# Centring a residual's target rows on VectorE instead of Pool, with loads in another order

### What is the reference?

```python
h  = relu(layernorm(x))
hs = layer_norm(h, ln1) * mask
ht = layer_norm(h_target, ln1) * mask      # (t - mean) * rsqrt(var + eps) * scale + bias
q, k, v = ht @ Wq + bq, hs @ Wk + bk, hs @ Wv + bv
probs = softmax(where(adj != 0, q k^T / sqrt(32), -1e30))      # per head
ht = ht + mask * ((probs @ v) @ Wo + bo)   # the residual: ht is the normalised target
ht = layer_norm(ht, ln2) * mask
out = x + ht + gelu(ht @ W1) @ W2
```

### What does the change do?

Pool's `residual` is gone. VectorE subtracts the mean and multiplies by the scale row in one pass (`centre`, at the start of `middle`); the reciprocal root, which already holds the node mask, multiplies in the residual sum, in the place where the mask multiplied the attention part. Pool's normalisations of the context begin one step earlier (13 instead of 14, and the third inside the loop). The loads of `x` for group 0 and of the target rows for group 1 are issued ahead of the last reciprocals' store, the last context store and the last context load.

```diff
--- before.py
+++ after.py
@@ -230,8 +230,7 @@
         s_r2 = sem("rstd_ready")
         s_relu = sem("relu_done")
         s_xn = sem("normalised")
-        s_cen = sem("residual_normalised")
-        s_res = sem("residual_scaled")
+        s_cen = sem("target_centred_and_scaled")
         s_tp = sem("rows_transposed")
         s_tc = sem("transposes_shifted")
         s_prj = sem("projected")
@@ -609,24 +608,25 @@
             store(i, 2)
 
 
+            def load_target(g):
+
+                sp.wait_ge(s_h2, GB * g)
+                sp.dma_start(htin[:], rows(h_target, g)).then_inc(s_htin, 16)
+
+            sp.wait_ge(s_mx, NPAIR * PCH)
+            sp.dma_start(xres, rows(x, 0)).then_inc(s_xr, 16)
+            load_target(1)
             store_reciprocals(TRIPS - 1, 1)
             store(TRIPS, -1)
             for r in range(2):
                 sp.wait_ge(s_cst[r], 16 * (NPAIR * DC // 2))
             load_context(NG - 1)
-            def load_target(g):
-
-                sp.wait_ge(s_h2, GB * g)
-                sp.dma_start(htin[:], rows(h_target, g)).then_inc(s_htin, 16)
-
+            sp.wait_ge(s_dst, 16 * NPAIR)
+            spread_reciprocals(NG - 1)
             for g in range(NG):
                 if g >= 1:
                     sp.wait_ge(s_out, 16 * g)
-                sp.dma_start(xres, rows(x, g)).then_inc(s_xr, 16)
-                if g == 0:
-                    load_target(1)
-                    sp.wait_ge(s_dst, 16 * NPAIR)
-                    spread_reciprocals(NG - 1)
+                    sp.dma_start(xres, rows(x, g)).then_inc(s_xr, 16)
                 if g + 2 < NG:
                     load_target(g + 2)
                 if g + 1 < NG:
@@ -679,19 +679,6 @@
                 small(pool.tensor_tensor(mean_r[:, k, :], mv_h[:, k, :, 0], rstd_h[:, k, :], ALU.mult))
                 pool.tensor_scalar(nbias_h[:, k, :], mean_r[:, k, :], -1.0, None, ALU.mult).then_inc(s_r2, 1)
 
-            def residual(g, js=range(GB)):
-
-
-                k = TARGETS[g]
-                pool.wait_ge(s_w1, 16)
-                pool.wait_ge(s_htin, 16 * (g + 1))
-                for j in js:
-                    pool.tensor_scalar(htin[:, j, :], htin[:, j, :], mv_h[:, k, j, 0:1], rstd_h[:, k, j:j + 1],
-                                       ALU.subtract, ALU.mult).then_inc(s_cen, 1)
-                for j in js:
-                    pool.wait_ge(s_cen, GB * g + j + 1)
-                    pool.tensor_tensor(htin[:, j, :], htin[:, j, :], s1_row[:], ALU.mult).then_inc(s_res, 1)
-
             def convert(b, k, s, count):
 
                 w = 2 * N // PIECES
@@ -701,7 +688,7 @@
                 pool.tensor_scalar(a, a.bitcast(I32), 0.0, NEG, ALU.is_equal, ALU.mult).then_inc(s_m, 1)
 
             WPIECES, SPLITS, SPLIT_FROM = 8, 4, 4
-            RESIDUAL_FROM, NORM_FROM = 12, 14
+            NORM_FROM = 13
 
             def normalise(g):
 
@@ -778,18 +765,13 @@
                         for n in range(SPLITS * (j - SPLIT_FROM), SPLITS * (j - SPLIT_FROM + 1)):
                             if n < 4 * WPIECES:
                                 split_weights(n // (2 * WPIECES), n // WPIECES % 2, n % WPIECES)
-                    if last and p == 1 and j >= RESIDUAL_FROM:
-                        if j < NORM_FROM:
-                            n = 2 * (j - RESIDUAL_FROM)
-                            residual(0, (n, n + 1))
-                        else:
-                            normalise(j - NORM_FROM)
+                    if last and p == 1 and j >= NORM_FROM:
+                        normalise(j - NORM_FROM)
 
             body(0, False)
             for i in range(1, TRIPS - 1):
                 body(i, False)
             body(TRIPS - 1, True)
-            normalise(NG - 2)
 
 
             def norm3(g):
@@ -823,14 +805,11 @@
                                        ALU.subtract).then_inc(s_glp, 1)
 
             norm3(0)
-            residual(1)
             for g in range(NG):
                 gelu_low(g)
                 add_x(g)
                 if g + 1 < NG:
                     norm3(g + 1)
-                if g + 2 < NG:
-                    residual(g + 2)
                 if g == 0:
                     normalise(NG - 1)
 
@@ -1209,9 +1188,19 @@
                 for w in range(BU):
                     step(i, w, False, False)
 
+            def centre(g):
+
+
+                if g == 0:
+                    dve.wait_ge(s_w1, 16)
+                dve.wait_ge(s_htin, 16 * (g + 1))
+                for j in range(GB):
+                    dve.scalar_tensor_tensor(htin[:, j, :], htin[:, j, :], mv_h[:, TARGETS[g], j, 0:1], s1_row[:],
+                                             ALU.subtract, ALU.mult).then_inc(s_cen, 1)
+
             def middle(g):
 
-
+                centre(g)
                 for j in range(GB):
 
                     dve.wait_ge(s_wo, GB * g + 2 * (j // 2) + 2)
@@ -1225,10 +1214,10 @@
                 gelu_low(g - 1, 1)
                 for j in range(GB):
                     dve.wait_ge(s_h1, GB * g + j + 1)
-                    tb = g * GB + j
-                    dve.wait_ge(s_res, tb + 1)
-                    dve.scalar_tensor_tensor(hid[:, j, :], hid[:, j, :], nmaskf[:, tb:tb + 1], htin[:, j, :],
-                                             ALU.mult, ALU.add).then_inc(s_h2, 1)
+                    dve.wait_ge(s_cen, GB * g + j + 1)
+
+                    dve.scalar_tensor_tensor(hid[:, j, :], htin[:, j, :], rstd_h[:, TARGETS[g], j:j + 1],
+                                             hid[:, j, :], ALU.mult, ALU.add).then_inc(s_h2, 1)
                 if g == 0:
                     copy_full(TRIPS, -1, 4)
                     denominators(TRIPS, -1)
```

### What does the profiler show before the change?

One profiled execution on the slowest core, in us unless ns is written; L12 is line 12 of the kernel. 1 busy time (PEld: TensorE's weight loads), 2 busy tenths in 40 slices (PEclk: granted clock), 3 DMA queues, 4 the chain that ended last, 5 costly groups with the idle time before them and its releaser, 6 DMA issues.

```text
span 685.3 us, 14939 instructions
## 1 busy us (share of the span) xinstructions
PE 655.8 (96%) x5625; PEld 505.1 (74%) x5625; DVE 549.5 (80%) x1020; ACT 526.7 (77%) x802; POOL 291.8 (43%) x420
## 2 busy tenths in 40 slices
PE   5999999999999999999999999999999986699998
PEld 4564777777777777777777777777777765589887
DVE  6997888898888889888888888888888861855732
ACT  3665899989998899999899989998999845133541
POOL 3584064036106503620550362055036932958512
PEclk9999999999999999999999999999999999699999
DMA  9978800600240060015006001500532014120110
GB/s 311 335 186 240 274 8 9 186 10 1 89 113 1 10 185 9 2 54 148 2 9 185 10 2 23 172 9 9 198 106 63 6 37 131 32 64 29 62 62 32
DMA packets 55600, 58.45 MB, mean 85 GB/s; under 512 B 19533, under 2 KB 46954, under 8 KB 53354
## 3 DMA queue, kind: packets, MB, share of 16 engines
q1 hardware_dynamic: 55530, 57.50, 29.0%
HBM read 42.74 MB, written 8.46 MB: 75 GB/s over the span
## 4 chain that ended last, share of the span: by engine, by line
PE 87%; DVE 4%; POOL 3%; DMA 3%; issue 1%; ACT 1%; SPq 1%; DVEq 0%; POOLq 0%
PE score L1396 17%; PE pv L1429 17%; PE trB L1417 12%; PE trC L1417 12%; PE trA L1417 10%; PE score L1526 2%; PE score L1347 1%; PE trC L1550 1%; PE trC L1551 1%; PE trC L1552 1%; DMA htin<-in_L_gnn_h_target 1%; PE pv L1550 1%; POOL htin L689 1%; PE pv L1551 1%; PE pv L1552 1%
## 5 line engine op out<-in xcount | busy, mean ns | idle before, releaser
L1154 DVE CUSTOM_DVE_ANT_0 prob<-score,mask 128x1024 f32<-128x1024 f32 x256 | 302.4, 1218 | 24.0 <-PE score L1396 20.5
L903 ACT ACTIVATE prob<-prob,minrow 128x2048 f32<-128x2048 f32 x128 | 256.2, 2002 | 5.3 <-POOL minrow L768 3.1
L1396 PE MATMUL score<-kst,qst 128*128 128x512 f32 x512 | 183.0, 439 | 0.5 <-DMA qst<-parts_scr 0.5
L768 POOL TENSOR_SCALAR minrow<-minhalf 128x1 f32<-128x1 f32 x128 | 37.0, 289 | 293.5 <-DVE minhalf L1154 256.0
L701 POOL TENSOR_SCALAR mask<-mask 128x256 f32<-128x256 int32 x112 | 120.8, 1079 | 8.9
L1429 PE MATMUL pv<-probT,vals 128*32 128x256 f32 x2048 | 123.8, 382 | 0.0
L1417 PE MATMUL trB<-ident,prob 128*128 128x128 f32 x704 | 107.7, 276 | 2.5 <-ACT probT L918 1.1
L1417 PE MATMUL trC<-ident,prob 128*128 128x128 f32 x704 | 107.0, 274 | 1.8 <-DVE probT L1132 1.5
L1417 PEld LDWEIGHTS trB<-ident,prob 128*128 128x128 f32 x704 | 82.5, 141 | 28.9 <-ACT prob L903 9.1
L1417 PEld LDWEIGHTS trC<-ident,prob 128*128 128x128 f32 x704 | 83.0, 140 | 21.9 <-ACT prob L903 6.2
L1417 PE MATMUL trA<-ident,prob 128*128 128x128 f32 x640 | 96.9, 274 | 0.1
(11 more groups left out here) (155 smaller groups left out, 843.1 us busy)
## 6 DMA issues: line engine op xcount, KB each, us to landing
mask<-in_adj SPq DMA_DIRECT2D x8, 2048.0 KB, 9.5
qst<-parts_scr SPq DMA_DIRECT2D x28, 256.0 KB, 10.0
kst<-qst SPq DMA_DIRECT2D x48, 128.0 KB, 2.5
parts_scr<-mask SPq DMA_DIRECT2D x6, 512.0 KB, 5.7
ctx_scr<-csum SPq DMA_DIRECT2D x16, 128.0 KB, 2.0
mask<-in_L_gnn_W SPq DMA_DIRECT2D x2, 1024.0 KB, 6.3
htin<-in_L_gnn_h_target SPq DMA_DIRECT2D x4, 512.0 KB, 5.8
mask<-in_x SPq DMA_DIRECT2D x4, 512.0 KB, 3.8
```

What stands on the lines that cost most here:

```text
L768: pool.tensor_scalar(minrow[:, t % (MR // 2):t % (MR // 2) + 1], minhalf[:, 2 * t % MR:2 * t % MR + 1], minhalf[:, (2 * t + 1) % MR:(2 * t ...
L903: act.activation(a, a, ACT.Exp, bias=minrow[:, t % (MR // 2):t % (MR // 2) + 1], scale=-1.0, accum_out=denrow[:, p % 2, c, h:h + 1]).then_ ...
L1154: dve.tensor_tensor_reduce(out=prob[:, PLACE[t % PR], half * CH:(half + 1) * CH], in0=score[n % 2][:], in1=mask[:, p % 2, c, half * CH:(ha ...
L1396: mm = pe.matmul(score[n % 2][:, k * GT:(k + 1) * GT], qst[:, p % 2, h, c * P:(c + 1) * P], kst[:, h, at:at + GT], start=True, stop=True)
```

### What were the times without the change?

| | |
|---|---|
| median of 3 runs | 687.31 us |
| the profiled execution | 687.07 us, span 685.3 us |
| TensorE matmul busy | 655.8 us (96%) |
| VectorE busy | 549.5 us (80%) |
| ScalarE busy | 526.7 us (77%) |
| Pool busy | 291.8 us (43%) |
| granted TensorE clock, mean | 0.99 |

### What was expected?

The prediction took TensorE to bound the kernel up to the last score, with the late target load holding the chain in the first feed-forward group. It summed 687.3 - 15.6 - 1.0 + 0.5 = 671.2 us, 669 to 675 in 8 of 10 cases.

### What happened to the run time?

The kernel now needs 2.3% less time.

| | before | after |
|---|---|---|
| median | 687.35 us (4 runs) | 671.38 us (4 runs) |
| the profiled execution | 687.07 us, span 685.3 us | 671.25 us, span 669.5 us |
| TensorE matmul busy | 655.8 us (96%) | 651.3 us (97%) |
| VectorE busy | 549.5 us | 554.1 us |
| Pool busy | 291.8 us | 258.2 us |

The ratio is 0.9767, 95% interval 0.9748 to 0.9786. One of the four executions after ran at a mean granted clock of 0.658 and took 934.49 us; the ratio leaves it out, and the other three took 671.19 to 671.50 us (median 671.25).

The account below looks back on a forecast made before the run.

Parts of the forecast that it names:

- The ceiling from a like stretch: Group 0, first feed-forward matmul to third output projection: 39.3 us against 23.7 us a group later, so 15.6 us removable.
- The pass on VectorE hidden in later groups: VectorE's one added pass per group (such a pass took 1.67 us) fits its waits of 1.30 and about 1 us.
- The new wait in group 0: VectorE just in time for group 0's third feed-forward product, up to 1 us of new waiting; 0.5 us in the sum.
- The gain ahead of group 0: At the loop's end, exp waited 1.29 us for Pool's row minimum behind residual work; about 1 us comes back.
- The load itself: The load of the second group's target rows follows the first residual sum, near 556 us, and lands near 563.
- The sum: Whole kernel: 687.3 - 15.6 - 1.0 + 0.5 = 671.2 us.
- The strongest other way: VectorE's low parts late in every group, 4 us each; store or context load slips; near 690 us; chance slower 0.02.

### Why was the prediction right, and where its terms were off?

Behind the attention loop the rows take the feed-forward in groups 0 to 3. The second of its two products needs gelu's result as a high part and a low part, which is what the high part leaves out; VectorE makes six of eight low parts, Pool two. While group 0 is in the feed-forward, VectorE, and before the change Pool, also work on group 1's rows.

**The main cause.** The kernel became 16 us faster because the load of the second group's target rows was moved ahead of the last context store and load. Its own condition, the end of the first residual sum, was met at 556.2 us before the change; it was issued at 570.3 us and landed at 578.1. Pool and VectorE stood for the rows, or for what is made of them:

```profile
578.29 4.84 POOL L689 TENSOR_SCALAR htin<-htin,mv_t,rstd_t 128x256 f32<-128x256 f32 x4 [18.02 <-DMA htin<-in_L_gnn_h_target]
...
583.92 3.98 DVE L1230 SCALAR_TENSOR_TENSOR mask<-mask,nmaskf,htin 128x256 f32<-128x256 f32 x4 [14.02 <-POOL htin L693]
```

Everything behind it (centring, residual sum, low parts, layer norm) came late, and TensorE stood still for 9.4 us, then worked in pieces at a granted clock of 0.50 (1.2 GHz; window, us, busy time of TensorE matmul, weight load, VectorE, ScalarE and Pool, granted clock, DMA share, GB/s):

```profile
586.00:597.00 11.00, 7.87 (x30) 6.69 (x31) 11.00 (x22) 0.60 (x2) 10.91 (x10) 0.50 0.18 49
```

After, the load is issued at 553.6 us and lands at about 558. With this order alone, Pool still doing the residual work, the kernel took 672.55 us against 687.52: 15.0 us, where the whole change brought 16.0. With the move to VectorE alone it took 680.02 us. These two runs are what shows the cause; the traces of before and after alone would fit either part. The load of `x` was moved together with that of the target rows, and no run parts the two; the target load is the one on the chain.

**The ceiling from a like stretch: right.** The prediction compared group 0, from its first feed-forward matmul to the third output projection (39.3 us), with the same work one group later (23.7 us), and called 15.6 us removable. After, group 0 took 25.7 us, 13.5 us less. Comparing stretches counted at once the idle time, the short waits and the slow clock, where the 9.4 us of the longest wait alone would have given little more than half of the gain.

**The pass on VectorE hidden in later groups: right.** The prediction held that VectorE's added centring pass would cost nothing behind group 0. VectorE had waited 1.30 us for the projection at that place. After, the pass of 1.66 us stands in that gap, and the wait for the projection's second half shrank from 0.97 to 0.79 us; from the third projection to the fourth 27.11 us passed (589.82 to 616.93), before 27.12.

**The new wait in group 0: right in place, too small, and for another reason.** The prediction expected VectorE just in time for the third rows of the second feed-forward product and put 0.5 us for it in the sum, at most 1. TensorE waited 1.6 us there, for the sum that frees its bank, and group 0 took 2.1 us more than its like stretch; the other 0.5 us was not traced. The cause was not VectorE's extra pass but Pool: with its residual work gone it came to its last context normalisation at 578.3 us, beside VectorE's layer norm, whose two passes took 2.15 and 3.10 us instead of 1.67 each. With that normalisation held back until 594 us, the passes took 1.67 and 1.66 us, the wait was gone, and the kernel took 669.4 to 669.7 us in the executions at full clock, some 1.8 us less. The step that failed is that only VectorE's own length was counted, not what the freed Pool would run beside it.

**The gain ahead of group 0: too small.** The prediction put 1.0 us there, for the row minimum that no longer waits behind residual work. Measured were 2.3 us. The row minimum gave what was expected: the wait of ScalarE's exponential for it fell from 1.29 to 0.23 us. The rest was not seen: Pool's third context normalisation ran beside VectorE's first residual sum before, and now ends as the sum begins, so the sum took 1.67 us instead of 3.09, and TensorE no longer waited 1.1 us for the copy behind it. The sum before and after, and the exponential after:

```profile
553.07 3.09 DVE L1230 SCALAR_TENSOR_TENSOR mask<-mask,nmaskf,htin 128x256 f32<-128x256 f32 x4
```

```profile
551.95 1.67 DVE L1219 SCALAR_TENSOR_TENSOR mask<-htin,rstd_t,mask 128x256 f32<-128x256 f32 x4
```

```profile
542.63 2.01 ACT L882 ACTIVATE prob<-prob,minrow 128x2048 f32<-128x2048 f32 x1 [0.23 <-POOL minrow L755]
```

With Pool's normalisations put back to their old steps in the changed kernel, the sum took 2.80 us, a wait of 0.9 us was back, and the one execution at full clock took 672.32 us, 1.1 us more.

**The load itself: sooner than predicted, without effect.** The prediction had it issued near 556 us and landed near 563; it was 553.6 and about 558. It was 4.4 us on its way, where before, issued within 1 us of two other loads of its size, it was 7.8. VectorE first takes the rows at 563.8 us, so nothing hung on it.

**The sum.** Forecast were 671.2 us, measured 671.38. That is closer than its terms, by luck: group 0 gave 13.5 us where 15.1 were counted, the part ahead of it 2.3 where 1.0 was. The two misses, -1.6 and +1.3 us, nearly cancel, and for the most part both have one root, Pool and VectorE slowing each other. What came with the move to VectorE, 2.3 us ahead of group 0 and the new wait in it, nearly cancels too: in the executions at full clock the new load order alone took 671.64 and 671.89 us, the whole change 671.19 to 671.50.

**The strongest other way** that the prediction named was that the context store and load would slip behind the target load and VectorE would be late in every group. Neither came. The last context store was issued at 562.7 us (before at 565.1), the load at 567.0 us (569.4), and TensorE had no wait after group 0.

**Why passes beside Pool's work were longer.** The Trainium skill, SBUF — State Buffer, section "SBUF: two separate sides", says that VectorE, in an operation with two inputs in SBUF, and Pool, when it reads SBUF, take one pair of ports in turn, and that the one that comes second waits for a whole instruction. The traces agree in kind: a pass of four VectorE operations with two such inputs took 1.67 us alone and up to 3.10 us beside Pool's products, and Pool's four products took 3.53 us there against 2.8 elsewhere. Beside Pool's centring, which reads SBUF too, such a pass took 1.80 us, and it was Pool's four operations that were longer, 5.90 us against 4.84 alone. That an operation waits for a whole one of the other engine no run here shows.

### What carries over to other kernels?

In a queue that issues in program order, look at what each load stands behind: a load whose own condition was met 14 us before its issue cost 15 us, and the work on another engine that the chain names after it was only late, not too long. Take the ceiling of a gain from the same stretch of work where it runs undisturbed, not from the longest wait alone. When an engine is relieved, ask what it runs next and at whose side: here that took back 1.8 us, and one wait that held Pool's work back returned it.

### What was not expected of the hardware?

In four of the six traces TensorE's granted clock fell to its lower level for a few microseconds at the start of group 0, behind an idle time of 1.9 us that stands in all six. In those of the kernels before and after it stayed at 1.00 there. The windows of the kernel after, in its profiled execution, and of the same kernel with Pool's last normalisation held back, in its own; the columns are us, busy time (instructions) of TensorE matmul, weight load, VectorE, ScalarE and Pool, granted clock, DMA share, GB/s:

```profile
566.00:568.00 2.00, 2.00 (x10) 1.48 (x9) 1.88 (x6) 1.71 (x4) 0.00 (x0) 1.00 0.02 5
```

```profile
566.00:568.00 2.00, 2.00 (x6) 1.62 (x5) 1.14 (x4) 1.09 (x2) 0.00 (x0) 0.50 0.01 4
```

In both, TensorE had been idle for 1.9 us up to 564.1 or 564.2 us, behind steady work. In the second the clock was 0.50, that is 1.2 GHz, and the matmuls started 0.43 us apart instead of 0.23. With the normalisation held back, the three executions at a mean clock of 1.000 took 669.43 to 669.73 us, the two at 0.997 took 670.85 and 671.00; likewise 671.64 and 671.89 against 673.21 and 673.51 us for the new load order alone. So executions of one kernel lie 1.4 to 1.6 us apart by the mean clock, as much as the smaller effects here; effects of that size were therefore read at equal mean clock. That it is this stretch in each of them is inferred, as one execution of each kernel was traced. The Trainium skill, TensorE: Matmul & The Clock Gate, section "What's actually happening", says that the window in which TensorE's activity is watched is free-running: "it doesn't reset when your kernel starts". By that, the same idle time could be judged in one way or the other. The runs agree as far as they go, with both outcomes for one program; what decides between them no run here shows.
